# Down products with stationary weights and 512 moving tokens in a fused attention, MoE and FFN kernel

### What does this kernel compute?

```python
xn = layernorm(x)                                   # x: (4, 1024, 256)
# attention: 16 heads, 4 kv heads, head size 16, rope, causal; then a MoE, top 2 of 8 experts
h = rmsnorm(xn) * attn_norm_w
s = xn + softmax(causal(rope(h @ w_q) @ rope(h @ w_k).T / 4)) @ (h @ w_v) @ w_o
hm = rmsnorm(s) * moe_norm_w
s = s + sum_over_top2(score[e] * ((silu(hm @ w1[e]) * (hm @ w3[e])) @ w2[e]))   # 256 -> 128 -> 256
# ternary FFN: 256 -> 704 -> 256, and its silu as the gate
f = silu((xn @ fg.T) * fg_s) * ((xn @ fu.T) * fu_s)
g = silu((f @ fd.T) * fd_s)
out = x + s * g
```

### What does the change do?

Both down products hold 128x128 of the weights stationary and move 512 tokens, so a chunk takes two column halves (k) in place of four token tiles and the sums come out transposed. FFN: ScalarE takes the silu with the scale per partition straight from PSUM, into gsT (in place of a VectorE scaling and a silu in SBUF); TensorE transposes it back, four 128x128 transposes to a bank, and the final multiply reads that bank. MoE: ScalarE copies the sums to moT, TensorE transposes them back, VectorE adds from that bank. The next batch's first qkv tile is projected behind the last down product. In expert step 8 the side work of the routing (ct) and the next gate product stand behind the up and down products.

```diff
-    (8, "b"): [("stats", 0)], (9, "b"): [("add", 0), ("norm", 0)], (10, "b"): [("stats", 1), ("xt", 0)],
-    (11, "b"): [("xt", 1)], (12, "b"): [("norm", 1)], (13, "b"): [("xt", 2), ("finish", 0, 0)],
-    (14, "b"): [("xt", 3), ("finish", 0, 1)],
+    (8, "b"): [("stats", 0)], (9, "b"): [("moe", 0), ("norm", 0)], (10, "b"): [("stats", 1), ("back", 0, 0)],
+    (11, "a"): [("xt", 0)], (11, "b"): [("back", 0, 1)], (12, "a"): [("xt", 1)], (12, "b"): [("norm", 1)],
+    (13, "b"): [("xt", 2)], (14, "a"): [("finish", 0, 0)], (14, "b"): [("xt", 3)], (15, "a"): [("finish", 0, 1)],
...
+        def gate_bank(c, u):
+            return (ps_spare[:, 1, :] if u else ps_main[:, 3, :]) if c else ps_spare[:, 1, :]
+        def moe_bank(c, u):
+            return ps_main[:, 2 - u, :] if c else ps_spare[:, 1, :]
...  ScalarE
                 def ffn_tail(c):
-                    act.wait_ge(fout_done.sem, fout_done.at(b, c + 1))
-                    v = gsil[:, c * CT:(c + 1) * CT, :].rearrange("p t d -> p (t d)")
-                    nc.scalar.activation(v, v, ACT.Silu).then_inc(gsil_done.sem, 1)
+                    act.wait_ge(fd_ps.sem, fd_ps.at(b, (c + 1) * FM))
+                    for k in range(KD):
+                        last = nc.scalar.activation(gsT[:, k, c * CH:(c + 1) * CH], ps_acc[:, k, :], ACT.Silu,
+                                                    scale=down_s[:, k:k + 1])
+                    last.then_inc(gsil_done.sem, 1)
+                def take_moe(c):
+                    act.wait_ge(md_ps.sem, md_ps.at(b, (c + 1) * NE))
+                    for k in range(KD):
+                        last = nc.scalar.activation(moT[:, k, :], ps_acc[:, k, :], ACT.Copy)
+                    last.then_inc(mo_out.sem, 1)
...  VectorE
-                def scale_out(c):
-                    dve.wait_ge(fd_ps.sem, fd_ps.at(b, (c + 1) * FM))
-                    nc.vector.tensor_tensor(gsil[...], ps_acc[...], down_s[...], ALU.mult)
...
+                def add_moe(c, u):
+                    dve.wait_ge(bk_ps.sem, bk_ps.at(b, 2 * c + u + 1))
+                    nc.vector.tensor_tensor(v, v, moe_bank(c, u), ALU.add).then_inc(moe_added.sem, 1)
                 def finish(c, u):
-                    dve.wait_ge(gsil_done.sem, gsil_done.at(b, CHUNKS))
-                    link(nc.vector.tensor_tensor(v, v, gsil[:, i:i + 2, :].rearrange("p t d -> p (t d)"), ALU.mult))
+                    dve.wait_ge(gt_ps.sem, gt_ps.at(b, 2 * c + u + 1))
+                    nc.vector.tensor_tensor(v, v, gate_bank(c, u), ALU.mult).then_inc(gmul_done.sem, 1)
...  TensorE, FFN
-                    for t in range(CT):
-                        for s in between[t:t + 1] if t < CT - 1 else between[t:]:
+                    for k in range(KD):
+                        for s in between[2 * k:2 * k + 2] if k < KD - 1 else between[2 * k:]:
                             spare_step(s)
-                        ins = three(o, hd, fdown, lambda a, k: a[:, j % 2, t * P:(t + 1) * P],
-                                    lambda a, k: a[:, m, :], [0], first=(m == 0 and t % 2 == 0), last=(m == FM - 1),
-                                    without="b" if whole else None)
+                        ins = three(ps_acc[:, k, :], fdown, hd, lambda a, _: a[:, m, k * P:(k + 1) * P],
+                                    lambda a, _: a[:, j % 2, :], [0], first=(m == 0), last=(m == FM - 1),
+                                    without="a" if whole else None)
...  TensorE, MoE
-                    for t in range(CT):
-                        ins = three(ps_acc[:, t // 2, t % 2 * D:(t % 2 + 1) * D], gu, wd2,
-                                    lambda a, k: a[:, n % 3, t * P:(t + 1) * P], lambda a, k: a[:, e, :], [0],
-                                    first=(e == 0 and t % 2 == 0), last=(e == NE - 1))
+                    for k in range(KD):
+                        ins = three(ps_acc[:, k, :], wd2, gu, lambda a, _: a[:, e, k * P:(k + 1) * P],
+                                    lambda a, _: a[:, n % 3, :], [0], first=(e == 0), last=(e == NE - 1))
...
                 for n in range(N_EX):
-                    gate(n)
+                    if n != NE + 1:
+                        gate(n)
...
-                    pe_side(BESIDE_EXPERTS.get((n, "a"), []))
+                    if n != NE:
+                        pe_side(BESIDE_EXPERTS.get((n, "a"), []))
                     up(n)
-                    if n:
+                    if n and n != NE:
                         weights(n)
                     if n >= 2:
                         down2(n - 2)
+                    if n == NE:
+                        pe_side(BESIDE_EXPERTS.get((n, "a"), []))
+                        gate(n + 1)
+                        weights(n)
                     pe_side(BESIDE_EXPERTS.get((n, "b"), []))
                 down2(N_EX - 2)
+                pe_side([("finish", CHUNKS - 1, u) for u in range(2)])
                 down2(N_EX - 1)
+                pe.wait_ge(xlo_done.sem, xlo_done.at(b, NORM_JOBS))
+                project(0)
+                pe_side([("back", CHUNKS - 1, u) for u in range(2)])
```

More of the change, by code:

```diff
@@ L212, in build @@
         scale_u = sb("scale_u", [P, FM], F32)
-        down_s = sb("down_s", [P, D], F32)
+        down_s = sb("down_s", [P, KD], F32)
         low_max = sb("low_max", [P, 4], F32)
@@ L281, in build @@
             [("hmT_hi", [P, KD, L], F32R), ("hmT_lo", [P, KD, L], F32R)])
-        ((ao, ot), (qk, ra, rb, parts)) = shared(
+        ((ao, ot), (qk, ra, rb, parts), (_, moT)) = shared(
             [("ao", [P, TILES, D], F32), ("ot", [P, 2, CH], F32)],
             [("qk", [P, 2, QK], F32), ("ra", [P, 2, QK], F32), ("rb", [P, 2, QK], F32),
-             ("parts", [P, 2, 3, QK], BF16)])
+             ("parts", [P, 2, 3, QK], BF16)],
+            [("below_moT", [P, 6 * QK], F32), ("moT", [P, KD, CH], F32)])
         low_row = sgf[0:1, 0, 0:P]
+        gsT = gsil[:, :, :].rearrange("p t d -> p (t d)").rearrange("p (k l) -> p k l", k=KD)
         aoT, gu, hd, hmT = [aoT_hi, aoT_lo], [gu_hi, gu_lo], [hd_hi, hd_lo], [hmT_hi, hmT_lo]
@@ L330, in build @@
         fd_ps = count("fd_ps", CHUNKS * FM)
-        fout_done = count("fout_done", CHUNKS)
         gsil_done = count("gsil_done", CHUNKS)
+        gt_ps = count("gt_ps", 2 * CHUNKS)
+        gmul_done = count("gmul_done", 2 * CHUNKS, 1)
         max_ps = count("max_ps", N_SPARE)
@@ L372, in build @@
         md_ps = count("md_ps", N_EX)
-        moe_added = count("moe_added", CHUNKS, 1)
+        mo_out = count("mo_out", CHUNKS, 1)
+        bk_ps = count("bk_ps", 2 * CHUNKS)
+        moe_added = count("moe_added", 2 * CHUNKS, 1)
         fin_done = count("fin_done", 2 * CHUNKS, 1)
@@ L463, in small @@
                 sp.dma_start(cos_t[:, :, :], cos2.rearrange("(t p) n -> p t n", p=P)).then_inc(small_in, 16)
-                sp.dma_start(down_s[:, :], fd_s.rearrange("(a n) -> a n", a=1).to_broadcast([P, D])).then_inc(small_in, 16)
+                sp.dma_start(down_s[:, :], fd_s.rearrange("(k p) -> p k", p=P),
+                             allow_slow_non_contiguous=True).then_inc(small_in, 16)
                 sp.dma_start(sin_t[:, :, :], sin2.rearrange("(t p) n -> p t n", p=P)).then_inc(small_in, 16)
@@ L616, in _ @@
             nc.gpsimd.memset(causal[:, :], 0.0).then_inc(fin_done.sem, 1)
-            nc.gpsimd.memset(vt[:, :, :, :], 1.0)
-            nc.gpsimd.memset(cT[:, :, :], 0.0)
+            nc.gpsimd.memset(vt[:, :, :, :], 1.0).then_inc(gmul_done.sem, 1)
+            nc.gpsimd.memset(cT[:, :, :], 0.0).then_inc(mo_out.sem, 1)
             link(nc.gpsimd.memset(pick[:, :, :], 0.0))
@@ L771, in ffn_tail @@
                 def ffn_tail(c):
-                    act.wait_ge(fout_done.sem, fout_done.at(b, c + 1))
-                    v = gsil[:, c * CT:(c + 1) * CT, :].rearrange("p t d -> p (t d)")
-                    nc.scalar.activation(v, v, ACT.Silu).then_inc(gsil_done.sem, 1)
+                    act.wait_ge(fd_ps.sem, fd_ps.at(b, (c + 1) * FM))
+                    if c == 0:
+                        wait_apart(act, fin_done.sem, fin_done.at(b, 0))
+                    for k in range(KD):
[7 more added lines that the diff above has]
+                    last.then_inc(mo_out.sem, 1)
                 preload(0, ACT.Silu)
@@ L784, in body @@
                         take_qkv(2 * j + 2)
+                    if c and m == 1:
+                        ffn_tail(c - 1)
                     act.wait_ge(fg_ps.sem, fg_ps.at(b, j + 1))
@@ L797, in body @@
                     nc.scalar.activation(hd_hi[:, j % 2, :], sgf[:, j % 2, :], ACT.Copy).then_inc(fhi_done.sem, 1)
-                    if c and m == 1:
-                        ffn_tail(c - 1)
                 ffn_tail(CHUNKS - 1)
@@ L830, in act_side @@
                                 .then_inc(ct_done.sem, 1)
+                        elif kind == "moe":
+                            take_moe(at[0])
                         elif kind == "xt":
@@ L866, in body @@
```

(119 more changed lines are left out.)

### Where does the old version spend its time?

One profiled execution on the slowest core, in us unless ns is written; L12 is line 12 of the kernel. 1 busy time (PEld: TensorE's weight loads), 2 busy tenths in 40 slices (PEclk: granted clock), 3 DMA queues, 4 the chain that ended last, 5 costly groups with the idle time before them and its releaser, 6 DMA issues.

```text
span 1284.9 us, 23897 instructions
## 1 busy us (share of the span) xinstructions
PE 1110.3 (86%) x7168; PEld 683.1 (53%) x7200; DVE 900.2 (70%) x1980; ACT 590.0 (46%) x900; POOL 350.2 (27%) x572
## 2 busy tenths in 40 slices
PE   1688999889898899979989889987998889998897
PEld 0465333367766433347777533335786553333776
DVE  7778888355687888555666878855577778873665
ACT  3543555633343455643234265563334335555332
POOL 5232111223333122212423311122242421212232
PEclk9999999999999999999988999999998999999999
DMA  6291000000238000000127300000011900000002
GB/s 171 74 109 16 2 2 2 18 17 5 69 66 89 2 3 2 2 18 17 30 73 83 41 2 2 2 18 18 1 50 53 120 5 2 2 2 18 17 18 66
DMA packets 49845, 42.02 MB, mean 33 GB/s; under 512 B 9568, under 2 KB 49184, under 8 KB 49696
## 3 DMA queue, kind: packets, MB, share of 16 engines
q1 hardware_dynamic: 49696, 40.21, 17.3%
HBM read 19.87 MB, written 4.19 MB: 19 GB/s over the span
## 4 chain that ended last, share of the span: by engine, by line
PE 45%; issue 23%; DVE 18%; POOL 7%; ACT 5%; DMA 2%; SPq 1%; POOLq 0%; another core or an unknown queue 0%; DVEq 0%; ACTq 0%
PE ps_acc L1474 10%; PE ps_spare L1300 8%; PE ps_main L1233 7%; PE ps_main L1454 6%; PE ps_acc L1233 4%; PE ps_spare L1233 4%; DVE mxa L1011 4%; POOL hd_lo L691 2%; ACT pexp L845 2%; DVE mxb L1011 2%; PE ps_spare L1304 1%; DVE rb L981 1%; PE ps_spare L1322 1%; DVE sgm L1210 1%; POOL gu_lo L709 1%
## 5 line engine op out<-in xcount | busy, mean ns | idle before, releaser
L845 ACT ACTIVATE pexp<-ps_main 128x1024 f32<-128x1024 f32 (+3 forms) x384 | 294.7, 810 | 205.7 <-PE ps_main L1454 202.6
L1011 DVE TENSOR_REDUCE mxa<-ps_spare 128x1 f32<-128x512 f32 (+3 forms) x432 | 273.0, 666 | 49.9 <-PE ps_spare L1300 25.8
L1300 PE MATMUL ps_spare<-ks,qs 96*128 96x512 bf16 (+3 forms) x768 | 231.3, 334 | 45.1 <-DVE mxa L1011 27.6
L701 POOL TENSOR_SCALAR_AFFINE_SELECT pexp<-pexp 128x256 f32<-128x256 f32 x256 | 103.5, 411 | 439.5 <-ACT pexp L845 438.6
L1454 PE MATMUL ps_main<-qs,ks 99*128 99x512 bf16 (+3 forms) x768 | 182.6, 326 | 10.9 <-ACT pexp L845 10.3
L1300 PEld LDWEIGHTS ps_spare<-ks,qs 96*128 96x128 bf16 x768 | 72.7, 97 | 212.4 <-DVE mxa L1011 122.5
L1474 PE MATMUL ps_acc<-pexp,vt 128*32 128x512 f32 (+3 forms) x1536 | 163.1, 498 | 6.2 <-POOL pexp L701 6.1
L709 POOL TENSOR_TENSOR gu_lo<-sgm,gu_hi 128x512 fp32r<-128x512 f32 x64 | 82.9, 1295 | 223.2 <-ACT gu_hi L865 223.1
L1011 DVE TENSOR_REDUCE mxb<-ps_spare 128x1 f32<-128x384 f32 (+3 forms) x176 | 110.1, 640 | 26.8 <-PE ps_spare L1304 26.4
L865 ACT ACTIVATE gu_hi<-sgm 128x512 fp32r<-128x512 f32 x64 | 40.5, 632 | 164.3 <-DVE sgm L1214 164.3
L1304 PE MATMUL ps_spare<-causal,identb 128*128 128x128 bf16 x512 | 99.7, 220 | 0.0
(11 more groups left out here) (196 smaller groups left out, 2270.5 us busy)
## 6 DMA issues: line engine op xcount, KB each, us to landing
xr<-in_L_attn_x_dram SPq DMA_DIRECT2D x100, 128.0 KB, 2.1
qs<-qkT SPq DMA_DIRECT2D x96, 128.0 KB, 6.7
out_dram<-x SPq DMA_DIRECT2D x16, 256.0 KB, 2.5
ks<-qkT SPq DMA_DIRECT2D x48, 64.0 KB, 5.6
stage_w<-in_L_attn_w_dram SPq DMA_DIRECT2D x4, 512.0 KB, 6.1
stage_w<-in_L_attn_w_dram SPq DMA_DIRECT2D x1, 1024.0 KB, 5.7
stage_w<-in_L_ffn_gate_w_dram SPq DMA_DIRECT2D x1, 704.0 KB, 6.2
stage_w<-in_L_ffn_up_w_dram SPq DMA_DIRECT2D x1, 704.0 KB, 7.6
```

The lines of the kernel that those rows point to most:

```text
L701: nc.gpsimd.affine_select(out=v, in_=v, compare_op=ALU.is_ge, fill=0.0, base=0, pattern=[[0, 2], [1, P]], channel_multiplier=-1)\
L845: nc.scalar.activation(pexp[:, n % 4, :, 0:w], ps_main[:, 2 * pr:2 * pr + 2, 0:w], ACT.Exp, scale=SCALE).then_inc(exp_done.sem, 1)
L1011: last = nc.vector.reduce_max(dst, ps_spare[:, bank_of(s), 0:nj * kn].rearrange("p (j n) -> p j n", j=nj), AX_X)
L1300: ins = nc.tensor.matmul(o, qs[0:SROWS, g * GH + j, qt * P:(qt + 1) * P], ks[0:SROWS, g, k0:k0 + kn], start=True, stop=not diag, skip_grou ...
```

### What were the times without the change?

| | |
|---|---|
| median of 3 runs | 1290.4 us (1288.54 to 1292.81) |
| the profiled execution | 1286.6 us |
| its span | 1284.9 us |
| TensorE (PE) busy | 1110.3 us (86%) |
| weight loads (PEld) busy | 683.1 us (53%) |
| VectorE (DVE) busy | 900.2 us (70%) |
| ScalarE (ACT) busy | 590.0 us (46%) |
| GpSimd (POOL) busy | 350.2 us (27%) |
| granted TensorE clock, mean | 0.979 of full speed |

### Did it help?

Run time went up by 1.4%.

| | before | after |
|---|---|---|
| median | 1289.47 us (1287.48 to 1292.81, 4 runs) | 1306.51 us (1302.85 to 1314.19, 4 runs) |
| the profiled execution | 1286.6 us | 1302.85 us |
| its span | 1284.9 us | 1301.0 us |
| PE / DVE / ACT busy | 1110.3 / 900.2 / 590.0 us | 1130.7 / 888.1 / 597.9 us |

The changed kernel is slower: the ratio to before is 1.0137, with a 95% interval of 1.0087 to 1.0188.

What follows compares the result with a forecast made beforehand. It took TensorE to set the pace in the expert stage and VectorE's rope chain at a batch's start. Its terms, -2.5 - 1.4 - 1.2 + 2.0 + 2.0, gave -1.1 us per batch, -4.4 over four: 1286 us, between 1274 and 1298.

Steps and rivals of the forecast that it cites:

- The step that failed: Expert stage: the first chunk's four transpose groups fall where TensorE is full, some overlapped, adding about 2.0 us per batch.
- stationary weights win nothing by themselves: Weights-stationary products: halving the matmul count leaves streaming time as is (1.40 against 1.41 us), weight loads already hidden.
- the reorder of the routing transpose wins the idle time and the half clock behind it: Second chunk's routing transpose: up and down products fill its wait, 2.5 us; the clock holds behind it, 1.4 us, per batch.
- the end of the FFN saves 1.2 us in a batch: FFN end: the VectorE scaling goes as ScalarE scales inside the silu, 1.2 us less ahead of the first exponential.
- the batch's end loses 2.0 us in a batch: Batch end: VectorE's sums start after two ScalarE copies and a transpose group, about 2.0 us later, moving the next rope.
- The way to the slower side: Routing wait only moves behind up and down products, TensorE still idles to half clock: 1302 us; 0.28 for slower overall.
- the two gains: Per batch: the routing reorder, 2.5 us idle and 1.4 us clock, and the FFN end's removed scaling, 1.2 us.
- the known costs: Per batch: 2.0 us for the first chunk's transposes in the expert stage and 2.0 us at the batch's end.
- the forecast's own sum: Per batch: -2.5 - 1.4 - 1.2 + 2.0 + 2.0 = -1.1 us, -4.4 us over four batches.

### Why was the prediction wrong?

The forecast was 1286 us, and the kernel took 1306.51 us. The main cause is one wait that the forecast did not see. Transposing the first chunk's expert sums back shares a PSUM bank with the transposes of the next batch's normalised rows, so these now have to wait until VectorE has added the sums out of that bank. In VectorE's list the add stood behind the row statistics of the second chunk, and these wait for the reload of x from memory. TensorE, which is full in that stretch, stood still for 2.6, 2.7, 2.8 and 1.2 us in the four batches, and in the third then ran an up product (the expert's second input product) of six matmuls in 2.35 us instead of 1.41 us. The step from expert 10 to expert 11 grew from 19.0 us to 31.6 us over four batches. With that add put ahead of the statistics, and nothing else changed, these waits were gone and the kernel took 1289.91 us: 16.6 us less, and level with the kernel before at 1289.0 us.

The step that failed is the one that said what the additions cost in the expert stage: that the first chunk's transposes "fall into the stretch where TensorE is full", about 2.0 us in a batch. It priced the transposes by their own time and did not follow the new order of waits behind them: what frees the bank, which engine does that, and what stands ahead of it in that engine's list. The 2.0 us were near what is left without the wait: with the add ahead, the stretch from expert step 10 to 15 took 103.1 us, against 93.3 us in the kernel before with only its expert order changed, 2.4 us more in a batch.

An engine's list is kept in order, and the trace shows it: the up product's matmuls needed nothing from the add, and yet started only at 951.11 us, behind the transposes that began at 950.35 us. The Trainium skill, page "TensorE: Matmul & The Clock Gate", section "Architectural detail: the array is 16× 32×32, not 1× 128×128", says that TensorE's queue can pull weight loads ahead of matmuls in flight and that VectorE's is strictly first in, first out. The trace agrees on the order of matmuls and of VectorE's instructions in this wait; it shows no weight load pulled ahead there, as the up product's first one began at 951.04 us.

The other points, one by one:

- That stationary weights win nothing by themselves was right. A down product took 1.41 us as twelve matmuls of 256 columns and 1.40 us as six of 512. The Trainium skill, the same page, section "Back-to-back issue gap", gives about 131 ns between sustained matmuls of 512 columns; here six took 1.40 us, 233 ns each, and the measurement decides.
- That the reorder of the routing transpose wins the idle time and the half clock behind it, 2.5 and 1.4 us in a batch, was right. The new order alone, on the kernel before, took 1273.86 us against 1289.0 us, 3.8 us in a batch. The granted clock behind this wait was 0.50 from 927 to 930 us in the kernel before, and 1.00 from 925 to 933 us at the same place with the new order.
- That the end of the FFN saves 1.2 us in a batch was nearly right: from the last FFN step's silu to the first expert the kernel took 601.6 us instead of 605.4 us, about 1.0 us in a batch.
- That the batch's end loses 2.0 us in a batch was nearly right: 58.4 against 51.6 us over four, 1.7 us each. What the early qkv tile is worth was not tried apart.
- The FFN was not in the sum. The change put the attention's score steps in pairs between the FFN's down matmuls. With them single again, and the add ahead of the statistics in both, the kernel took 1286.36 us in place of 1289.91 us, ten runs each: the pairs cost about 3.5 us. What else the FFN lost stays open: its second half took 6.3 us more in the changed kernel than before, but two executions with the same FFN code differ by 2.4 us there.
- The way to the slower side that the forecast named, 1302 us because the routing wait would only move, was not what happened. That wait fell from 14.6 to 2.3 us.

So the two gains and the known costs were sized well, and the loss is the wait. With the measured terms the forecast's own sum is -3.8 - 1.0 + 2.4 + 1.7 = -0.7 us in a batch; four of these and 3.5 us for the FFN make 0.7 us above the kernel before, an estimate that the 0.9 us measured with the add ahead bears out. The whole account by medians: the reorder -15.1 us, the transposed sums with all that hangs on them +16.1 us, the place of one add +16.6 us, together, before rounding, the 17.5 us between 1306.51 us and the 1289.0 us of before.

### What carries over to other kernels?

When a change makes two results share a bank, follow the release: which instruction empties it, what stands ahead of that instruction in its engine's list, and whether any of that waits for memory. Put work that frees a full engine's buffers ahead of work that waits for a load. And time the parts of a change apart: here the reorder alone was worth 15.1 us, and the rest of the change hid it.

### What did the hardware show that was not expected?

A wait on TensorE cost more than its idle time, but not every time. VectorE's add held TensorE up for 2.59, 2.70, 2.81 and 1.17 us in the four batches. In the first the granted clock stayed at 1.00, from 316 to 328 us, and the step from expert 10 to 11 took 7.7 us against 4.9 us with the add moved ahead of the statistics: little more than the idle time. In the second the clock behind the wait was 0.50, which is the lower of its two levels (1.2 and 2.4 GHz), from 636.0 to 639.4 us. In the third it was 0.50 from 951 to 953 us, after 1.00 from 920 to 944 us, and the up product there took 2.35 us instead of 1.41 us; the step took 9.3 us against 5.3 us, 4.0 us for 2.81 us of idle time. With the add moved ahead the clock was 1.00 in the stretch that answers to this, from 940 to 944 us.

The FFN's time differs between executions of the same code, and the clock with it. In the kernel before, FFN steps 0 to 5 took 30.9, 31.7 and 30.9 us in the first, second and fourth batch, at a granted clock of 1.00, and 33.2 us in the third, at a mean of 0.90. In the kernel with the new order alone all four took 33.1 to 33.9 us, at 0.90 to 0.91. A difference of some us there, between two single profiles, is not by itself the change's.
